# Scores in three PSUM banks, evenly spread maxima, and chosen rows normalised in their slots ahead of the scatter

## The edit

In the first feed-forward block, x itself is gathered, with its mean and inverse deviation, and normalised in the slots. VectorE passes on and takes the statistics of only the first half before the block's result; rows that were chosen get a factor of zero when x is normalised. When the result is there, the chosen rows' new value is formed in the slots, its statistics taken, and the normalised row is added during the transposes, by one matmul per 128 columns (`turn_slots`). The scattered values enter x only in the output slots O, by `scatter`. The second half's pass-on, statistics, normalisation and transposes move behind the first rotation. Scores use three banks, sums one instead of two. Maxima, keys and queries get new places in the schedule. The copy of the selection matrix moves from GpSimd to ScalarE, the bias additions move behind the second rotation, and the filler of 58 matmuls is replaced by one of 20. The diff is cut to its core:

```diff
-        ps_h, ps_hT, ps_out, ps_scat, ps_rows = banks[0:2], banks[2:4], banks[0:4], banks[4:6], banks[5][:, 0:D]
+        ps_h, ps_hT, ps_out, ps_scat = banks[0:2], banks[2:4], banks[0:4], banks[4:6]
+        WIDE = D if beside is None else RSTD + 1
+        ps_rows = banks[5][:, 0:WIDE]
...
+        def take_hidden(dve, n):
+            dve.wait_ge(h_turned, n + 1)
+            nc.vector.tensor_copy(hT[:, n, :], ps_hT[n][:, 0:PART]).then_inc(hT_ready, 1)
+
+        def pass_on_and_normalise(dve):
+            mine, other = GROUPS
+
+            def pass_on(f):
+                for t in range(f * T // 2, (f + 1) * T // 2):
+                    dve.wait_ge(gathered, t // 2 + 1)
+                    last = nc.vector.scalar_tensor_tensor(x[:, t, 0:D], m.xn[:, t, 0:D], passed[:, t:t + 1], x[:, t, 0:D], ALU.mult, ALU.add)
+                last.then_inc(passed_on, 1)
+                dve.wait_ge(passed_on, f + 1)
+
+            pass_on(0)
+            dve.wait_ge(rows_and_xgT_ready, 1)
+            nc.vector.scalar_tensor_tensor(xn_rows[:, :], ps_rows[:, 0:D], xg_rows[:, MEAN:MEAN + 1],
+                                           xg_rows[:, RSTD:RSTD + 1].to_broadcast([P, D]), ALU.subtract, ALU.mult).then_inc(slot_step, 1)
+            beside.moments_of(dve, 0)
+            beside.fold(dve, 0)
+            dve.wait_ge(other_ready, 1)
+            nc.vector.tensor_tensor(other_rows[mine, :], other_rows[mine, :], xg_rows[mine, 0:D], ALU.add).then_inc(slot_step, 1)
+            for n in range(2):
+                take_hidden(dve, n)
+            beside.normalise(dve, 0, range(ST))
+
+            dve.wait_ge(weights_taken, 1)
+            dve.wait_ge(blk_ready, 1)
+            dve.wait_ge(slot_step, 2)
+            nc.vector.scalar_tensor_tensor(new_rows[mine, :], ps_blk[mine, :], xg_weight[mine, 0:1], other_rows[mine, :],
+                                           ALU.mult, ALU.add).then_inc(slot_step, 1)
+            dve.wait_ge(other_ready, 2)
+            dve.wait_ge(slot_step, 3)
+            nc.vector.tensor_tensor(new_rows[mine, :], new_rows[mine, :], out_rows[mine, :], ALU.add).then_inc(slot_step, 1)
+            dve.wait_ge(slot_step, 4)
+            nc.vector.bn_stats(slot_stats[mine, :], new_rows[mine, :]).then_inc(slot_step, 1)
+            dve.wait_ge(slot_step, 5)
+            nc.vector.bn_aggr(slot_moments[mine, :], slot_stats[mine, :]).then_inc(slot_step, 1)
+            dve.wait_ge(slot_step, 6)
+            nc.vector.tensor_scalar(slot_var[mine, :], slot_moments[mine, 1:2], EPS, None, ALU.add).then_inc(slot_step, 1)
+            nc.vector.scalar_tensor_tensor(value_rows[mine, :], ps_blk[mine, :], xg_weight[mine, 0:1], out_rows[mine, :], ALU.mult, ALU.add)\
+                .then_inc(slot_step, 1)
+            dve.wait_ge(slot_root, 1)
+            for dst in (normed_rows[mine, :], vals_lo[mine, :]):
+                nc.vector.tensor_scalar(dst, new_rows[mine, :], slot_moments[mine, 0:1], slot_rstd[mine, 0:1], ALU.subtract, ALU.mult)\
+                    .then_inc(slot_step, 1)
+            dve.wait_ge(slot_step, 10)
+            nc.vector.tensor_tensor(vals_lo[other, :], normed_rows[mine, :], vals_lo[mine, :].bitcast(F32), ALU.subtract)\
+                .then_inc(beside.slots_normed, 1)
+            beside.fold(dve, 1)
+            nc.vector.tensor_copy(vals_hi[mine, :], value_rows[mine, :]).then_inc(slot_step, 1)
+            dve.wait_ge(slot_step, 11)
+            nc.vector.tensor_tensor(vals_hi[other, :], value_rows[mine, :], vals_hi[mine, :].bitcast(F32), ALU.subtract)\
+                .then_inc(beside.values_ready, 1)
+            beside.pass_on = pass_on
...
-                beside.fill(pool)
-                beside.root(pool, 0)
+                beside.fill(pool, passed)
+                pool.wait_ge(slot_step, 7)
+                nc.gpsimd.tensor_tensor(slot_rstd[GROUPS[0], :], slot_var[GROUPS[0], :], m.minus_half[GROUPS[0], 0:1], ALU.pow)\
+                    .then_inc(slot_root, 1)
...
-            act.wait_ge(gathered, 1)
-            nc.scalar.activation(xg_rows[:, :], ps_rows, ACT.Copy).then_inc(rows_and_xgT_ready, 1)
-            act.wait_ge(gathered, 2)
+            act.wait_ge(gathered, T // 2)
+            first = slice(0, D) if beside is None else slice(MEAN, RSTD + 1)
+            nc.scalar.activation(xg_rows[:, first], ps_rows[:, first], ACT.Copy).then_inc(rows_and_xgT_ready, 1)
+            act.wait_ge(gathered, T // 2 + 1)
             nc.scalar.activation(xgT[:, :, :].rearrange("p k s -> p (k s)"), ps_xgT, ACT.Copy).then_inc(rows_and_xgT_ready, 1)
+            if beside is not None:
+                act.wait_ge(slot_step, 1)
+                nc.scalar.activation(xg_rows[GROUPS[0], 0:D], ps_rows[GROUPS[0], 0:D], ACT.Copy)
+                nc.scalar.activation(other_rows[GROUPS[0], :], ps_rows[GROUPS[1], 0:D], ACT.Copy).then_inc(other_ready, 1)
...
+                nc.scalar.activation(out_rows[GROUPS[0], :], ps_blks[1][GROUPS[1], :], ACT.Copy, scale=xg_weight[GROUPS[1], 0:1])\
+                    .then_inc(other_ready, 1)
+                return
...
-                    last = nc.tensor.matmul(ps_rows[rows, :], onehot[:, t + i, :], m.xn[:, t + i, :], start=t == 0, stop=t == T - 2)
-            last.then_inc(gathered, 1)
+                    src = m.xn[:, t + i, :] if beside is None else x[:, t + i, 0:WIDE]
+                    last = nc.tensor.matmul(ps_rows[rows, :], onehot[:, t + i, :], src, start=t == 0, stop=t == T - 2)
+                last.then_inc(gathered, 1)
...
-                keep_warm(WARM_ADDS, banks[5])
-
-    return added, ADDS
...
-    steps[-1] += [("X", 0, k) for k in range(DK)] + [("P", 0, ab) for ab in range(2)] + [("X", 1, k) for k in range(DK)]
-    steps[-1] += [("V", 0, 0)] + [("K", 0, h) for h in range(2)] + [("Q", 0, 0)] + [("K", 0, h) for h in range(2, 4)] + maxima[0]
+    steps[-1] += [("X", 0, k) for k in range(DK)] + [("P", 0, ab) for ab in range(2)] + [("V", 0, 0)]
+    steps[-1] += [("K", 0, h) for h in range(2)] + [("Q", 0, 0)] + [("K", 0, h) for h in range(2, 4)]
+    steps[-1] += maxima[0][:2] + [("X", 1, k) for k in range(DK)] + maxima[0][2:]
     steps[-1] += [("Q", 0, 1), ("P", 1, 0), ("Z", 0, 0), ("P", 1, 1)]
-    spread(maxima[1], 1, 5)
-    spread([("K", 1, 0), ("K", 1, 1), ("Q", 1, 0)], 5, 7)
-    steps[6] += [("V", 1, 0), ("Z", 0, 1)]
-    spread(maxima[2], 8, 14)
-    spread([("K", 1, 2), ("K", 1, 3), ("Q", 1, 1)], 12, 15)
-    steps[15] += [("Z", 1, 0)]
-    spread(maxima[3], 16, 28)
+    spread(maxima[1], 0, 4)
+    spread([("K", 1, 0), ("K", 1, 1), ("Q", 1, 0)], 3, 5)
+    steps[5] += [("Z", 0, 1)]
+    spread(maxima[2], 5, 14)
+    steps[8] += [("V", 1, 0)]
+    spread([("K", 1, 2), ("K", 1, 3), ("Q", 1, 1)], 11, 14)
+    steps[14] += [("Z", 1, 0)]
+    spread(maxima[3], 15, 29)
...
-SUMS_AT = [min(last + LAG, NE) for last in LAST_OF]
+SUMS_AT = [min(last + LAG - 1, NE) for last in LAST_OF]
...
-    def root(self, pool, f):
+    def root(self, pool, f, passed):
+
         pool.wait_ge(self.var_ready, f + 1)
         self.nc.gpsimd.tensor_tensor(self.rstd[:, f, :], self.var_eps[:, f, :], self.m.minus_half[:, 0:ST], ALU.pow)\
             .then_inc(self.rstd_ready, 1)
-
-    def fill(self, pool):
+        pool.wait_ge(self.rstd_ready, f + 1)
+        self.nc.gpsimd.tensor_tensor(self.rstd_left[:, f, :], self.rstd[:, f, :], passed[:, f * ST:(f + 1) * ST], ALU.mult)\
+            .then_inc(self.masked_ready, 1)
+
+    def normalise(self, dve, f, part):
+        dve.wait_ge(self.masked_ready, f + 1)
+        for i in part:
+            t = f * ST + i
+            self.nc.vector.tensor_scalar(self.m.xn[:, t, :], self.m.x[:, t, 0:D], self.moments[:, t, 0:1], self.rstd_left[:, f, i:i + 1],
+                                         ALU.subtract, ALU.mult).then_inc(self.xn_ready, 1)
...
-        pool.wait_ge(self.sel_loaded, 16)
-        nc.gpsimd.tensor_copy(self.sel[:, :, :], self.sel_in[:, :, :]).then_inc(self.ready, 1)
-
-
-def causal_attention(nc, m, w, router, x_done, program, block, tag="c"):
+        self.root(pool, 0, passed)
...
-            layernorm(0, range(ST))
-            dve.wait_ge(*x_done)
-            w.moments_of(dve, 1)
-            layernorm(1, range(ST // 2))
             for m in range(-1, NE + 1):
                 for kind, a, b in SCHEDULE[m]:
                     if kind == "P":
-                        if (a, b) == (0, 1):
-                            layernorm(1, range(ST // 2, ST))
+                        if (a, b) == (0, 0):
+                            w.pass_on(1)
                         rotate(a, b)
                     if (kind, a, b) == ("V", 0, 0):
                         dve.wait_ge(w.ready, w.READY)
                     if kind == "V":
                         values(a)
+                    if (kind, a, b) == ("V", 0, 0):
+                        w.moments_of(dve, 1)
+                    if (kind, a, b) == ("M", 0, 2):
+                        w.normalise(dve, 1, range(ST))
...
+            rotate_second_half()
```

(131 more changed lines are left out.)

29 lines of the change are left out of this document (16 added, 13 removed).

## The program it belongs to

```python
x = x + lightning_attention(layernorm(x))
x = x + ffn(layernorm(x))          # "a": the change is in this one
x = x + attention(layernorm(x))    # and in this one
x = x + ffn(layernorm(x))          # "b"

def ffn(x):                        # (4, 1024, 256), K = 64 chosen rows of each batch element
    weights = x @ W_r + b_r
    topk_vals, topk_idx = top_k(weights, K)
    xg = take_along_axis(x, topk_idx)
    blk = gelu(xg @ W1 + b1) @ W2 + b2
    vals = blk * (wg * gate)
    return zeros.at[topk_idx].add(vals) + x * (~sel_mask)

def attention(x):                  # 16 query heads in 4 groups, 4 key heads, head size 16
    q, k, v = rope(x @ Wq + bq), rope(x @ Wk + bk), x @ Wv + bv
    att = softmax(where(mask, q @ k.T / sqrt(d), -inf))
    return (att @ v) @ Wo + bo     # query heads of a group have their weights and sums folded
```

## Where the time went without the edit

| | before |
|---|---|
| time, median of 3 | 367.04 us (366.7 to 367.16) |
| time of the profiled execution | 366.89 us |
| its span on the core of the page | 364.0 us |
| TensorE matmul busy | 349.6 us, 96% |
| VectorE busy | 260.3 us, 72% |
| ScalarE busy | 208.6 us, 57% |
| GpSimd busy | 173.9 us, 48% |
| share of the chain that ended last: TensorE, VectorE, ScalarE | 81%, 9%, 5% |

### Its profile

One profiled execution on the slowest core, in us unless ns is written; L12 is line 12 of the kernel. 1 busy time (PEld: TensorE's weight loads), 2 busy tenths in 40 slices (PEclk: granted clock), 3 DMA queues, 4 the chain that ended last, 5 costly groups with the idle time before them and its releaser, 6 DMA issues.

```text
span 364.0 us, 6357 instructions; the slowest of 8 cores (363.5 to 364.5 us)
## 1 busy us (share of the span) xinstructions
PE 349.6 (96%) x2150; PEld 259.6 (71%) x2150; DVE 260.3 (72%) x627; ACT 208.6 (57%) x446; POOL 173.9 (48%) x182
## 2 busy tenths in 40 slices
PE   8999999999999999999999999998999999989985
PEld 7876887777877877887777867765765756645754
DVE  4896796687787587686686798786856396762753
ACT  2797767466756465666466666375243556374553
POOL 4467476457656466476457767565142100020620
PEclk9999999999999999999999999999999999999999
DMA  7990102008101001000000000018100000000002
GB/s 195 220 296 37 58 3 72 2 1 257 37 21 53 0 5 54 1 1 2 2 0 0 3 1 3 1 20 265 34 0 0 2 1 2 1 2 0 2 1 58
DMA packets 9381, 15.57 MB, mean 43 GB/s; under 512 B 2563, under 2 KB 6276, under 8 KB 9222
## 3 DMA queue, kind: packets, MB, share of 16 engines
q1 hardware_dynamic: 8806, 14.92, 13.9%
q10 hardware_dynamic: 544, 0.26, 0.2%
HBM read 14.65 MB, written 0.52 MB: 42 GB/s over the span
## 4 chain that ended last, share of the span: by engine, by line
PE 81%; DVE 9%; ACT 5%; issue 3%; POOL 1%; DVEq 0%; POOLq 0%; ACTq 0%
PE proj L1004 16%; PE ps_w L1115 12%; PE ps_o L1076 7%; PE ps_s L1055 7%; PE ps_o L1070 7%; PE ps_u L1089 5%; PE ps_b_c L2055 3%; PE ps_y_c L2079 3%; PE ps_o L1140 2%; PE ps_f_c L2007 2%; PE ps_f_c L1986 2%; DVE part_max_c L1776 2%; DVE qT L592 1%; PE ps_f_c L1967 1%; PE ps_f_c L2021 1%
## 5 line engine op out<-in xcount | busy, mean ns | idle before, releaser
L920 POOL TENSOR_TENSOR swapped<-swapped,sin_sb 128x512 f32<-128x512 f32 x40 | 53.2, 1335 | 36.4 <-ACT swapped L796 36.3
L944 POOL TENSOR_TENSOR v_dec_lo<-v_dec,v_dec_hi 128x512 fp32r<-128x512 f32 x28 | 36.2, 1294 | 37.4 <-ACT v_dec_hi L831 37.1
L1004 PE MATMUL proj<-xnT_hi,wkq_hi 128*128 128x512 f32 x74 | 43.2, 583 | 0.1
L934 POOL TENSOR_TENSOR q_dec<-qT,outer_sb 128x512 f32<-128x512 f32 x28 | 41.0, 1463 | 4.1 <-DVE qT L592 2.5
L795 ACT ACTIVATE swapped<-proj 64x512 f32<-64x512 f32 x37 | 22.0, 595 | 25.9 <-PE proj L1004 25.8
L820 ACT ACTIVATE v_dec<-v_rows,vdecay_sb 128x128 f32<-128x128 f32 x112 | 35.6, 389 | 0.3
L840 ACT ACTIVATE oT_hi<-ps_o 128x512 fp32r<-128x512 f32 x28 | 16.6, 594 | 32.6 <-PE ps_o L1076 32.6
L592 DVE TENSOR_TENSOR qT<-qT,swapped 128x512 f32<-128x512 f32 x32 | 32.9, 1048 | 1.5 <-POOL swapped L920 1.4
L1055 PE MATMUL ps_s<-qT,kT 128*128 128x512 f32 x64 | 33.3, 602 | 0.7 <-DVE qT L592 0.5
L634 DVE TENSOR_TENSOR oT_lo<-ps_o,oT_hi 128x512 fp32r<-128x512 f32 x28 | 19.3, 690 | 18.9 <-ACT oT_hi L840 18.8
L1076 PE MATMUL ps_o<-scores,v_rows 128*128 128x512 f32 x64 | 32.7, 593 | 0.0
(11 more groups left out here) (331 smaller groups left out, 877.0 us busy)
## 6 DMA issues: line engine op xcount, KB each, us to landing
raw_wo<-in_wo SPq DMA_DIRECT2D x4, 512.0 KB, 3.5
w<-in_w SPq DMA_DIRECT2D x2, 1024.0 KB
raw_kq<-in_wkq SPq DMA_DIRECT2D x3, 640.0 KB, 3.7
x_sb<-in_x SPq DMA_DIRECT2D x4, 256.0 KB, 4.9
rope_c<-in_a_rope SPq DMA_DIRECT2D x1, 1024.0 KB, 7.3
decay_sb<-in_decay SPq DMA_DIRECT2D x1, 768.0 KB, 11.6
outer_sb<-in_outer SPq DMA_DIRECT2D x1, 768.0 KB, 11.2
sel_in_c<-in_a_sel SPq DMA_DIRECT2D x1, 768.0 KB, 6.4
```

The lines of the kernel that those rows point to most:

```text
L920: nc.gpsimd.tensor_tensor(swapped[:, r % NSWAP, :], swapped[:, r % NSWAP, :], sin[:, f * HALF:(f + 1) * HALF], ALU.mult)\
L934: nc.gpsimd.tensor_tensor(q_dec[:, s % 2, :, :], qT[:, f, :, i * P:(i + 1) * P], outer[:, g * GROUP:(g + 1) * GROUP, :], ALU.mult).then_in ...
L944: nc.gpsimd.tensor_tensor(v_dec_lo[:, n % 2, :], v_dec[:, n % 2, :], v_dec_hi[:, n % 2, :].bitcast(F32), ALU.subtract)\
L1004: last = nc.tensor.matmul(dst, lhs(k, a), rhs(k, b), start=i == 0, stop=i == len(PRODUCTS) - 1)
```

## Expected

TensorE was taken as the bound except at the handover from feed-forward block to attention, a serial chain. Net 1.2 us there, plus 3.0 in the scores, less 1.2 for the scatter: 3.0 of 367.0, so 364.0 us; 361.0 to 366.6 expected.

## Timing with the edit

The edit hardly moved the run time (+0.23%).

| | before | changed |
|---|---|---|
| median of 20 runs | 366.97 us (366.65 to 368.01) | 367.71 us (366.85 to 369.95) |
| ratio | | 1.0023, 95% interval 1.0012 to 1.0033 |
| profiled execution | 366.89 us | 367.95 us |
| its span, slowest and fastest core | 364.5, 363.5 us | 366.2, 364.0 us |
| granted clock by core | 0.996 to 1.000 | 0.992 to 0.996 on seven, 1.000 on core 4 |

What follows compares the result with a forecast made beforehand.

Steps and rivals of the forecast that it cites:

- most of it is given back at once: Between the maxima: the second half's normalisation (1.38 us) and transposes (1.64 us), no longer hidden, cost 1.5 to 2.5 us.
- The strongest way to the slower side: Slot chain over 7 us, late transposes holding maxima and projection 3 us, third bank moving waits to ScalarE: 368.2 us; slower 0.10.
- The handover itself: Feed-forward block to attention: chain from the chosen rows' values to the first projection about 6.0 us instead of 9.5, saving 3.5.
- 0.35 to 0.47 us for a VectorE step: In the slot chain behind the block's result: time of each of about six full-width VectorE steps.
- The extra normalisation ahead of the hidden layer: Before the feed-forward block's hidden layer: an added normalisation costs 0.3 us, taken off the handover's saving.
- The third bank for scores and the new places of maxima: In the scores: a third bank and more even spread remove about half of TensorE's waits, 3.0 us.
- the scatter of the block's values among the attention's outputs: The values' scatter returns as eight matmuls, 0.76 us for four, up to 1.5 us, of which 1.2 is counted.
- half of two waits: In the scores: about half of TensorE's 4.1 us for exponentials and 2.4 us for maxima goes, 3.0 us.
- the next limit: In the scores: ScalarE limits next, so not all of TensorE's waiting is removed.

## Looking back

### Why the prediction was wrong

The prediction was 364.0 us, 3.0 us faster; the kernel took 367.7 us, 0.7 us slower.

The main cause that nothing was gained is where the second half of x, its last four tiles, went. Before, its statistics, normalisation and transposes were done before the first half's rotation ended, while TensorE projected that half or would have waited for its rotation. Now the normalisation and the transposes stand between the first half's maxima, where TensorE has nothing to hide them behind: it waits 0.93 us for the normalised rows and then spends 2.57 us on the transposes and slot matmuls (one core's figures). From the first maximum to the second half's projection it is 6.7 us instead of 3.34, and all that follows starts from that projection: its keys come 8.9 us later, and the last exponential 47.2 us after these (8.8 and 47.9 us before). With the normalisation and the transposes of the second half left out, this stretch took 4.0 us and the kernel 365.1 us, 2.6 us less. The prediction saw this ("most of it is given back at once") but sized it at 1.5 to 2.5 us, 2.0 in its sum; it is 3.3 to 3.6 us. This term takes back nearly the whole of the 3.8 us that the handover from the feed-forward block to the attention gained. That the transposes could be hidden again ahead of the first keys, with the rest of the change kept, was not tried.

What made it slower was not in the prediction at all: TensorE's clock. With the transposes moved away, TensorE stood idle for 1.32 us ahead of the first keys, where it had been 0.44 us. On six of eight cores the granted clock then fell to 0.50 for 3.4 us, matmuls of 512 columns started 0.43 instead of 0.23 us apart, and the first maximum came 1.0 to 1.3 us later. With five filler matmuls in that gap no core showed the fall, and the kernel took 366.90 us, the time of the kernel before (366.97 us). The strongest way to the slower side, as the prediction named it, was a chain on the chosen rows of over 7 us together with late transposes of 3 us and a third bank that only moves the wait. The transposes cost that; the chain was not slow, and the third bank gave part of its gain. That the kernel did come out slower is therefore no confirmation of this way.

The handover itself was judged well: the first projection was to come 3.5 us closer to the feed-forward block's result, and came 3.8 us closer on the core whose clock stayed up and 3.9 on the best. The upper of the prediction's 0.35 to 0.47 us for a VectorE step was read from a row of ScalarE; the steps took 0.40 to 0.48 us, so it did no harm. The extra normalisation ahead of the hidden layer, put at 0.3 us, came with a way to the block's result that is 0.6 us longer. On three cores the projection came 0.5 to 1.3 us later than on the others: ScalarE's first copy waited for the last transfer of the attention's weights, which landed at 259.9 to 260.1 us. In the kernel before it had landed by 259.5 us on every core and the copy started at 261.6 us or later, so the longer chain had covered it. These three cores were the slowest of that execution (366.0 to 366.2 us). The prediction had no term for this either, and what it costs at the end was not tried apart. With the filler the projection came 0.3 to 0.6 us later on three cores, so a part of the 0.8 us that the filler won may belong here and not to the clock.

The third bank for scores and the new places of maxima were to give 3.0 us, less 1.2 us for the scatter of the block's values among the attention's outputs. They give 1.3 us less 0.5 us for the half of the scatter among the scores: with the new banks and places alone the kernel before took 365.86 us, 1.1 us less and hardly clear of the noise, and the changed kernel with two banks again took 369.6 us and 1.3 us longer for the scores. The error was to take half of two waits as gain. The waits for maxima did not change (2.4 and 2.5 us). Those for exponentials fell by 2.0 us (5.3 to 3.3 us), but once the bank was free TensorE ran into the next wait, 1.1 us for the rows weighed by GpSimd, and not only into ScalarE, which the prediction had named as the next limit. The tail behind the scores, where the other half of the scatter is, grew by 0.45 us, so the scatter cost about 1.0 us where 1.2 was counted.

So the sum reads, on a core whose clock stays up: 0.61 for the longer way to the block's result, -3.78 for the handover, +3.35 for the second half's way to its projection, +0.09 and -0.77 for the new places and the scores, +0.45 for the tail, about zero, where 0.3 - 3.5 + 2.0 - 1.8 was forecast; and 0.8 us for the clock on top, by the medians without and with the filler. Three steps thus make up the 3.7 us between forecast and measurement: the second half's late normalisation and transposes, taken 1.4 us too low; the scores, their new places and the scatter, taken 1.5 us too high in gain (1.8 against 1.3 - 0.5 - 0.45, about 0.3); and the clock, left out, 0.8 us.

### What to carry to other kernels

Work that is moved off a chain has to land in a gap, and the gap it leaves is a change too: ask what fills the old place. Here the transposes had been hidden and had kept TensorE busy (1.04 us of them, with 0.44 us of idle time behind), and were moved to where they did neither. When a wait is to be removed, look for the one that ends next after it, and count only the difference.

### What the runs showed of the hardware

An idle time of 1.32 us on TensorE, between two stretches of matmuls, was followed by a fall of the granted clock to 0.50 for 3.4 us on six of eight cores and not on the other two, in one execution of the changed kernel. Of the three profiled kernels with this gap, the changed one, the one without the second half's transposes and the one with two banks, six, three and five cores fell there; of the three without it, the kernel before, with or without the score part, and the one with the filler, none did at this place. In the last 3 us of the program, cores of all six fell, for up to 2.9 us, so a mean clock a little under 1.000 alone does not tell of this gap. The 20 timed runs bear it out: in each of them one to seven cores of the changed kernel had a mean granted clock of 0.995 or less, and in 25 runs of the kernel before no core had less than 0.996. The time is that of the slowest core, so one core that falls can be enough. The range of the 20 runs grew too, from 366.65 to 368.01 us before to 366.85 to 369.95 us; with the filler it was 366.40 to 367.44 us.

The Trainium skill, "TensorE: Matmul & The Clock Gate", section "Part 1: The HAM clock gate (the "warmup" mystery)", says that the clock gate follows how busy TensorE has recently been, and that the number of slow matmuls at the start of one and the same kernel varies from run to run. The traces agree in kind, in the middle of a kernel: the fall came only in kernels with the idle gap, and the number of cores with a low mean clock varied from one to seven over the runs.
